# Statistics moved between stages, parts stored one by one, and transfers of sorted blocks issued by ScalarE

### What is the reference?

```python
x = L0_attn_encoding                                  # (4, 1024, 128)
xn = _layernorm(x)
x = x + _L0_attn_ref(xn, R) + _L0_ffn_ref(xn, ...)    # causal attention; 16 experts, top 2, and a shared one
xn = _layernorm(x)
x = x + _L1_attn_ref(xn, ...) + _L1_ffn_ref(xn, ...)
...
# _L1_attn_ref: 16 heads of width 8, no mask
attn = softmax(einsum('bhqd,bhkd->bhqk', q, k) / sqrt(8)); ctx = einsum('bhqk,bhkd->bhqd', attn, v)
...
# _L1_ffn_ref: RMS norm, down to 64, RoPE, 16 causal heads of width 4, up, RMS norm, 8 experts with top 2
hid = silu(einsum('td,edf->tef', t, w1)) * einsum('td,edf->tef', t, w3)
y = einsum('ted,te->td', einsum('tef,efd->ted', hid, w2), gate)
```

### What was edited?

- The statistics of batch b + 2 (load of x, `stats0`, `stats1`, `moments`) leave the window of b and become items of the stretch before it; the rest of the front stays in the window.
- `parts_out` stores all parts of a kind no longer in one item but one part in each; the causal attention's parts get buffers of their own (`parts_c`, in `tmp[3]` and `tmp[4]`), so that `parts_c0` no longer waits for the first kind's stores. The durations given to the scheduler for these stores and for `stack_in` are longer.
- In the window `stack_in(G)` is put in only once the row maxima of group G - 2 have been put in.
- Loads of sorted blocks from the third group on (`sort_in`) and all stores of them (now `sort_store`) are issued by ScalarE instead of SyncE.

```diff
@@ -428,6 +428,7 @@
...
         done = part = 0
+        bring, placed = [], first
         known = tuple(sorted(clocks.items())), first_ready, tuple(landed), tuple(drained[-2:])
...
@@ -451,9 +452,7 @@
...
                         if G + RING < end:
-                            self.add("stack_in", G + RING)
-                        if G % PER == 2 and b + 2 < B:
-                            self.add("x_in", b + 2)
+                            bring.append(G + RING)
                 if G == end - 1:
...
@@ -480,6 +479,7 @@
...
                 self.add("max_rows", G)
+                placed = G
             elif what == "outputs":
...
@@ -487,6 +487,8 @@
...
                 outgoing.append((G, half))
+            while bring and bring[0] <= placed + RING - 1:
+                self.add("stack_in", bring.pop(0))
 
...
@@ -634,6 +636,12 @@
...
         return xT, w.op("SP", ("routes_out", 1, 0), 0.5, at, lands=2.3), at
+
+    def statistics(w, b, given):
+
+        at = w.op("SP", ("x_in", b), 0.5, given, lands=2.5)
+        at = chain(w, "front", b, "DVE", (("stats0", 0.9), ("stats1", 0.9), ("moments", 1.3)), at)
+        w.op("ACT", ("front", b, "moments"), 1.6, at)
 
...
@@ -722,7 +730,7 @@
...
         if b in SORTED:
-            w.op("SP", ("join_out", b), 0.5, joined)
+            joined = w.op("SP", ("join_out", b), 0.5, joined, lands=2.3)
             counted = w.op("POOL", ("count", b), 3.5, routed)
...
@@ -745,7 +753,7 @@
...
             if g + 2 < SORT_GROUPS:
-                ins.append(w.op("SP", ("sort_in", b, g + 2), 0.5, at, ins[-1], lands=2.5))
+                ins.append(w.op("ACT", ("sort_in", b, g + 2), 0.1, turned[-1], ins[-1], lands=2.5))
         users, gates_of = [], {}
...
@@ -765,7 +773,7 @@
...
                 outs.append(w.op("ACT", ("sort_out", b, g), 0.6, downs[-1], last(outs), last(stored, 2)))
-                stored.append(w.op("SP", ("sort_out", b, g), 0.5, outs[-1], last(stored), lands=2.3))
+                stored.append(w.op("ACT", ("sort_store", b, g), 0.1, outs[-1], last(stored), lands=2.3))
             if n == 1 and g + 1 < SORT_GROUPS:
...
@@ -792,17 +800,22 @@
...
         w.op("POOL", ("stage_v", PER * b), 0.6, v)
-        out = w.op("SP", ("parts_out", b, 0), 2.0, three, lands=2.5)
-        near = w.op("SP", ("stack_in", PER * b), 2.7, out, lands=4.0)
-        far = w.op("SP", ("stack_in", PER * b + 1), 2.7, near, lands=5.0)
+        out = w.op("SP", ("parts_out", b, 0, 0), 1.8, one)
+        out = w.op("SP", ("parts_out", b, 0, 1), 1.8, two, out)
+        out = w.op("SP", ("parts_out", b, 0, 2), 3.6, three, out, lands=5.0)
+        near = w.op("SP", ("stack_in", PER * b), 5.0, out, lands=3.5)
+        far = w.op("SP", ("stack_in", PER * b + 1), 5.0, near, lands=5.0)
         vc = do("DVE", "v_c", 0.9, do("PE", "v_c", 1.0, c, closed), var)
...
         tc = do("ACT", "turn_c", 1.1, do("PE", "turn_c", 1.0, rot, vc), two)
-        p0 = do("ACT", "parts_c0", 1.0, tc, out)
+        p0 = do("ACT", "parts_c0", 1.0, tc)
         p1 = do("ACT", "parts_c1", 1.0, do("DVE", "parts_c1", 1.2, p0))
         p2 = do("ACT", "parts_c2", 1.0, do("DVE", "parts_c2", 1.2, p1))
-        w.op("SP", ("stack_in", PER * b + 2), 2.7, w.op("SP", ("parts_out", b, 1), 3.0, p2, far, lands=2.5), lands=4.0)
+        out = w.op("SP", ("parts_out", b, 1, 0), 2.0, p0, near)
+        out = w.op("SP", ("parts_out", b, 1, 1), 2.0, p1, out)
+        out = w.op("SP", ("parts_out", b, 1, 2), 2.0, p2, out, lands=2.5)
+        w.op("SP", ("stack_in", PER * b + 2), 5.0, out, far, lands=4.0)
         taken, at = [tc, qk], None
...
@@ -830,6 +843,7 @@
...
             opening(w, 0, mixed[0], mixed[-1], tiled, None, turned)
+            given = mixed[0]
         else:
...
@@ -837,16 +851,18 @@
...
                 freed = freed[1], freed[1], freed[2], freed[3]
-            _, scattered, closed, _, res = closing(w, b - 1, kept)
+            _, scattered, closed, given, res = closing(w, b - 1, kept)
             for n in SORT_IN.get(b, ()):
...
             opening(w, b, None, None, None, res, closed)
+        if b + 2 < B:
+            statistics(w, b + 2, given)
         w.run(plan)
...
             at = LOADS_OF * plan.mixtures.index((b + 2, 0))
-            *late, turned = front(b + 2)
+            *late, turned = front(b + 2)[FRONT_FIRST.index("normal0"):]
         if b == 0:
...
@@ -932,6 +948,7 @@
...
         parts = [tmp[5 + n // 2][:, n % 2 * HALF:(n % 2 + 1) * HALF].bitcast(BF16) for n in range(2 * PARTS)]
+        parts_c = [tmp[4][:, 0:HALF].bitcast(BF16), tmp[4][:, HALF:].bitcast(BF16), tmp[3][:, 0:HALF].bitcast(BF16)]
         fill = [heads_out[:, n * HALF:(n + 1) * HALF].bitcast(BF16) for n in range(2)]
...
@@ -1196,28 +1213,26 @@
...
 
-            def parts_out(b, kind):
-                if b:
+            def parts_out(b, kind, part):
+                if b and part == 0:
                     last = PER * b - PER + GROUPS * kind + GROUPS - 1
...
                         sp.wait_ge(stack_loaded[G % RING], loaded(G))
-                done = 3 * PARTS * b + (2 * PARTS if kind else 0)
-                for part in range(PARTS):
-                    if kind == 0:
-                        last = part == PARTS - 1
-                        slots = slice(PARTS * part, PARTS * (part + 1) - last), slice(part, PAIRED, PARTS)
-                        for n, scratch in enumerate((scratch_q[0], scratch_k[0])):
-                            sp.wait_ge(s["part_done"], done + 2 * part + n + 1)
-                            to, src = scratch[:, slots[n], :], parts[2 * part + n]
-                            sp.dma_start(to, src.unsqueeze(1).to_broadcast([P, PARTS - last, S])).then_inc(s["parts_stored"], 16)
-                            if last:
-                                sp.dma_start(scratch_rest[n][:, 0, :], src).then_inc(s["parts_stored"], 16)
-                    else:
-                        rows = HEADS * HDC
-                        sp.wait_ge(s["part_done"], done + part + 1)
-                        sp.dma_start(scratch_q[1][:, part, :], parts[part][0:rows, :]).then_inc(s["parts_stored"], 16)
-                        for shift in range(PARTS):
-                            sp.dma_start(scratch_k[1][shift, :, (part - shift) % PARTS, :], parts[part][rows:2 * rows, :]).then_inc(s["parts_stored"], 16)
+                if kind == 0:
+                    last = part == PARTS - 1
+                    slots = slice(PARTS * part, PARTS * (part + 1) - last), slice(part, PAIRED, PARTS)
+                    for n, scratch in enumerate((scratch_q[0], scratch_k[0])):
+                        sp.wait_ge(s["part_done"], 3 * PARTS * b + 2 * part + n + 1)
+                        to, src = scratch[:, slots[n], :], parts[2 * part + n]
+                        sp.dma_start(to, src.unsqueeze(1).to_broadcast([P, PARTS - last, S])).then_inc(s["parts_stored"], 16)
+                        if last:
+                            sp.dma_start(scratch_rest[n][:, 0, :], src).then_inc(s["parts_stored"], 16)
+                else:
+                    rows = HEADS * HDC
+                    sp.wait_ge(s["part_done"], 3 * PARTS * b + 2 * PARTS + part + 1)
+                    sp.dma_start(scratch_q[1][:, part, :], parts_c[part][0:rows, :]).then_inc(s["parts_stored"], 16)
+                    for shift in range(PARTS):
+                        sp.dma_start(scratch_k[1][shift, :, (part - shift) % PARTS, :], parts_c[part][rows:2 * rows, :]).then_inc(s["parts_stored"], 16)
 
...
@@ -1297,14 +1312,9 @@
...
                     sp.wait_ge(s["pv_done"], QUAD0[PER * WINDOW_OF[b]])
-                before = b * SORT_GROUPS + g
-                if before >= 2:
-                    sp.wait_ge(s["sx_psum"], before - 1 if g >= 2 else b * SORT_GROUPS)
+                if b:
+                    sp.wait_ge(s["sx_psum"], b * SORT_GROUPS)
                 sp.dma_start(in_blocks(block_x[g % 2], g), block_rows(sorted_x[b], g)).then_inc(block_loaded[g % 2], 16)
-
-            def sort_out(b, g):
-                sp.wait_ge(s["sy_ready"], b * SORT_GROUPS + g + 1)
-                sp.dma_start(block_rows(sorted_y[b], g), in_blocks(block_y[g % 2], g)).then_inc(block_stored[g % 2], 16)
 
...
@@ -1344,8 +1354,6 @@
...
                     sort_in(*how)
-                elif what == "sort_out":
-                    sort_out(*how)
                 elif what == "bring":
...
@@ -1489,8 +1497,7 @@
...
                         pool.wait_ge(block_stored[n], groups_stored(n, b + 1, 0))
-                    pool.wait_ge(s["turned_ready"], min(WINDOW_OF[b], B - 1) + 1)
-                    pool.wait_ge(s["tc_psum"], min(WINDOW_OF[b], B - 1) + 1)
+                    pool.wait_ge(s["parts_stored"], parts_done(min(WINDOW_OF[b], B - 1), 1))
                     if b:
...
@@ -1746,7 +1753,7 @@
...
                 dve.wait_ge(s["part_done"], done)
-                dve.tensor_tensor(src[:], src[:], parts[(2 * part, 2 * part + 1, part)[which]], ALU.subtract).then_inc(s["left_done"], 1)
```

(20 more changed lines are left out.)

### Where does the old version spend its time?

The page is one execution under the profiler, slowest core; times in us unless marked ns, Lnnn a source line. Parts: engine busy times, 40 slices in busy tenths (PEclk is TensorE's granted clock), DMA queues, the critical chain, the costliest instruction groups (busy, mean ns, idle before and its releaser), DMA issues.

```text
span 1885.2 us, 36828 instructions
## 1 busy us (share of the span) xinstructions
PE 1770.6 (94%) x13861; PEld 812.1 (43%) x13947; DVE 1337.5 (71%) x1896; ACT 1214.3 (64%) x2347; POOL 373.5 (20%) x656
## 2 busy tenths in 40 slices
PE   6988899999999999999989999999879999999999
PEld 3664322345464322344554222354645222354656
DVE  6858698877478898785668898692555898691345
ACT  2352378788661578888541678888845778888721
POOL 2002200000046100000066000000265223300342
PEclk9999899999899999999899999999989899999999
DMA  6234610100053210110154010100174112100131
GB/s 203 70 115 97 181 29 18 30 21 19 25 160 97 63 29 18 30 36 3 36 176 122 11 30 19 32 24 3 55 205 120 30 37 57 47 26 14 45 102 54
DMA packets 97200, 117.23 MB, mean 62 GB/s; under 512 B 13048, under 2 KB 54968, under 8 KB 96768
## 3 DMA queue, kind: packets, MB, share of 16 engines
q1 hardware_dynamic: 93952, 108.58, 20.5%
q0 software_dynamic: 3072, 6.30, 1.2%
HBM read 71.67 MB, written 42.37 MB: 60 GB/s over the span
## 4 chain that ended last, share of the span: by engine, by line
PE 76%; issue 6%; ACT 6%; POOL 4%; DVE 3%; SPq 3%; DMA 2%; another core or an unknown queue 0%; ACTq 0%; POOLq 0%; DVEq 0%
PE ps L2442 21%; PE ps L2412 18%; PE ps L2369 10%; PE ps L2271 4%; PE ps L2312 4%; PE ps L2301 3%; PE ps L2533 3%; ACT prob L2058 2%; PE ps L2356 2%; PE ps L2453 2%; PE ps L2550 1%; PE ps L2185 1%; POOL prob L1406 1%; POOL sorted_x L1469 1%; PE ps L2228 1%
## 5 line engine op out<-in xcount | busy, mean ns | idle before, releaser
L2058 ACT ACTIVATE prob<-ps 128x512 f32<-128x512 f32 (+2 forms) x1104 | 568.6, 585 | 144.6 <-PE ps L2412 104.7
L1831 DVE TENSOR_REDUCE row_max<-ps 128x2 f32<-128x1024 f32 (+3 forms) x512 | 566.3, 1118 | 129.4 <-PE ps L2369 106.2
L2412 PE MATMUL ps<-q_stack,k_stack 80*128 80x512 bf16 (+5 forms) x1706 | 450.8, 368 | 24.9 <-ACT prob L2058 9.9
L1831 DVE TENSOR_REDUCE late_max<-ps 128x2 f32<-128x1024 f32 (+3 forms) x384 | 416.3, 1084 | 62.0 <-PE ps L2369 39.3
L2058 ACT ACTIVATE spread_w<-ps 128x512 f32<-128x512 f32 (+1 forms) x560 | 295.3, 593 | 71.2 <-PE ps L2412 52.7
L2369 PE MATMUL ps<-k_stack,q_stack 64*128 64x512 bf16 (+4 forms) x1792 | 314.1, 366 | 18.1 <-DMA q_stack<-scratch_rest 11.4
L2442 PE MATMUL ps<-prob,v_ones 128*32 128x512 f32 (+3 forms) x3040 | 305.4, 483 | 1.5 <-ACT spread_w L2058 0.5
L2412 PEld LDWEIGHTS ps<-q_stack,k_stack 48*128 48x128 bf16 (+2 forms) x1792 | 121.4, 96 | 342.6 <-ACT prob L2058 155.7
L2369 PEld LDWEIGHTS ps<-k_stack,q_stack 64*128 64x128 bf16 (+1 forms) x1792 | 81.1, 93 | 295.0 <-DVE row_max L1831 101.6
L1991 ACT ACTIVATE prob<-ps 128x512 f32<-128x512 f32 (+1 forms) x86 | 51.3, 596 | 202.1 <-PE ps L2301 201.4
L2442 PE MATMUL ps<-spread_w,v_ones 128*32 128x512 f32 (+2 forms) x1568 | 156.0, 480 | 0.3
(11 more groups left out here) (237 smaller groups left out, 1921.0 us busy)
## 6 DMA issues: line engine op xcount, KB each, us to landing
spread_w<-scratch_r SPq DMA_DIRECT2D x128, 128.0 KB, 2.9
k_stack<-scratch_k SPq DMA_DIRECT2D x32, 256.0 KB, 3.8
q_stack<-scratch_q SPq DMA_DIRECT2D x32, 256.0 KB, 4.7
scratch_q<-tmp SPq DMA_DIRECT2D x8, 768.0 KB
scratch_k<-tmp SPq DMA_DIRECT2D x8, 768.0 KB
k_stack<-scratch_k SPq DMA_DIRECT2D x96, 64.0 KB, 2.2
q_stack<-scratch_q SPq DMA_DIRECT2D x96, 64.0 KB, 2.2
scratch_k<-tmp SPq DMA_DIRECT2D x36, 128.0 KB
```

Source lines behind the costliest of these rows:

```text
L1831: dve.tensor_reduce((nm_late if lo else nm[G % 2])[:, t, j], both, AX_X, ALU.max).then_inc(s["ring_used"], 1)
L2058: act.activation(to, src, ACT.Exp, scale=SCALES[kind_of(G)]).then_inc(s["p_ready"], 1)
L2412: ins[n] = pe.matmul(dst[n][:, to], with_rest(k_stack, G, head)[:, kc * P:(kc + 1) * P], with_rest(q_stack, G, head)[:, lo:hi], start=k == ...
```

### How long did it take before?

| | us |
|---|---|
| median of 3 runs | 1884.86 (1882.41 to 1894.41) |
| the profiled execution, its own time | 1886.99 |
| span in its trace | 1885.2 |
| TensorE matmuls busy | 1770.6 (94% of the span) |
| VectorE, ScalarE, GpSimd busy | 1337.5 (71%), 1214.3 (64%), 373.5 (20%) |
| chain that ended last | TensorE 76%, issue 6%, ScalarE 6%, GpSimd 4%, VectorE 3%, SyncE's issues 3%, DMA 2% |

### What happened to the run time?

New time over old: 0.9885, so faster.

| | before | after |
|---|---|---|
| median, us | 1884.54 (1882.41 to 1894.41, 4 runs) | 1867.82 (1864.66 to 1869.28, 4 runs) |
| span of the profiled execution | 1885.2 | 1866.4 |
| mean granted clock of TensorE | 0.974 | 0.982 |

The ratio is 0.9885, 95% interval 0.9864 to 0.9906: 16.7 us or 1.15% faster, where 8.9 us were forecast.

The account below looks back on a forecast made before the run. The prediction took TensorE to bound the kernel in the windows. Its terms, -5 + 1.5 - 3 - 4 + 1.5 = -9 us, gave 1876 us, range 1862 to 1888.

Parts of the forecast that it names:

- Statistics out of the windows: First two windows: without the square root's two table loads, TensorE's wait of 2.52 us goes, 2 x 2.5 = 5 us off.
- Statistics in the stretches: Stretches: statistics cost VectorE some 3 us and ScalarE 1.5 to 2.8 us each, mostly hidden; +1.5 us in all.
- End of the first stretch: Row maxima's transfers, issued late behind eight stack transfers on SyncE, make TensorE wait 2.99 us; 3 us expected back.
- Fourth stretch: SyncE stands 12.83 us at a sorted-block store; freed of that queue, the stack comes about 4 us earlier: -4 us.
- ScalarE's issues: Middle of the gate chain: ScalarE now issues 30 transfers of sorted blocks, +1.5 us over those stages.
- Stack transfers behind the row maxima: Windows: stacks put behind the row maxima change nothing, since no wait there ends on them.

### Why the direction was right and the size wrong

The main cause of the gain is the clock of TensorE in the first two windows. There the square root of a later batch's statistics needed two ScalarE table loads, TensorE waited 2.5 us for the next exponentials, and behind that wait it worked at 1.2 instead of 2.4 GHz for 17 us in each window. Without the square root the half level at that place lasts 6.8 us. That is 10.2 us less lost to the clock in the two windows, and with the two waits up to 15 us; putting the statistics back into the windows, alone, made these 15.2 us longer.

- **Statistics out of the windows, forecast -5 us: this is the step that failed.** The term was sized by the wait alone, 2 x 2.5 us. The mechanism, two table loads that TensorE waits for, was right; the size was not: the two windows are 17.2 us shorter (290.4 to 279.7 and 288.9 to 282.4), and 12 to 15 of them are this term (17.2 less the 4.9 of the start of window 1, told below; 15.2 by putting it back). The same trace had the rest: TensorE's granted clock was 0.50 from 483 to 500 us. The forecast had the window's mean of 0.96 before it and made no term of it. With the statistics moved alone in the kernel before, the two windows were 14.3 us shorter; with them put back alone in the kernel after, 15.2 us longer, at 8.5 and 11.9 us lost to the clock in them. A square root that nothing uses, put into these two windows of the kernel after, made them 13.8 us longer for two waits of 2.4 us; in the last two windows, which never held statistics, 13.7 us longer. The rest of the gain in window 1 is its start, which the forecast had no term for: before, TensorE came in from a wait of 2.99 us and ran its first 10 us at half clock, 4.9 us lost; now it waits 0.93 us and starts at full clock.
- **Statistics in the stretches, forecast +1.5 us.** Stretches 2 and 3 are 1.9 and 0.7 us longer. With the statistics moved alone in the kernel before they were 4.5 and 4.3 us longer, 4.1 of the latter lost to the clock, and the whole kernel gained 7.0 us, where putting them back cost it some 15 us. What in the rest of the change makes the difference was not tried.
- **End of the first stretch, forecast -3 us for SyncE's late issue of the row maxima.** The stretch is 3.3 us shorter, and by the two traces mostly for this reason: the maxima are copied at the same time (207.8 and 207.7 us), are issued 0.03 instead of 5.2 us later, and TensorE's last wait is 0.93 us, for VectorE, instead of 2.99 us for the transfers. That is 2.1 us; the other 1.2 us are a pause of TensorE of 1.25 us just before it that is gone, which the forecast did not have. But the planner's order moves this end by as much: with all of the change but the statistics SyncE was on time as well, the maxima were copied 2.5 us later (210.3 us), and the stretch was only 0.7 us shorter; with the statistics alone SyncE still held the maxima up (TensorE waited 2.09 us), and it was 3.8 us shorter. So that the whole came to 3 us was in part luck.
- **Fourth stretch, forecast -4 us for parts no longer stuck behind a store of a sorted block.** Right in the end: -3.8 us, TensorE's wait for the stack 8.01 to 1.80 us. With the statistics moved alone the stretch was 0.5 us longer, with all the rest of the change 4.4 us shorter; parts, longer planned times and ScalarE's issues were not tried apart. The forecast had the stack come about 4 us earlier; its transfers start 18.7 us sooner in the stretch, and yet its end moves by 3.8 us only, with TensorE busy for 121.4 against 120.2 us of it. So the number is right, and the size of the step behind it is not.
- **ScalarE's issues, forecast +1.5 us.** Each of the 30 takes 0.37 us; the tail is 0.7 us longer, which is within what it differs by between traces. They were not tried by themselves.
- **Stack transfers behind the row maxima, forecast 0.** Windows 3 and 4 changed by +0.6 and +1.7 us, and 1.7 us more went to the clock in the last; with the rest of the change and the old place of the statistics window 1 was 3.6 us shorter, less than the 4.9 us that its start at full clock gave, and window 2 was 1.6 us longer. Right, as far as stage times tell; it was not tried by itself.

By stages, windows 1 and 2 gained 17.2 us against 5 forecast and the others 1.6 against 4; so the error is in the first, where 15.1 us less went to the clock. The time, 1867.8 us, lies in the range of 1862 to 1888 us, but 8 us below the point of 1876; that it is more than 1% faster had been given a chance of 0.18.

On the table loads, the Trainium skill (page "ScalarE: Activation LUTs", "What ACT_TABLE_LOAD costs") gives about 1283 ns for the load and 1380 ns more of drain for every switch. The trace agrees on the load, 1.28 us each, and shows no such drain: from the start of the first load to the end of the second 2.79 us passed (879.31 to 882.10). On the clock, the Trainium skill (page "TensorE: Matmul & The Clock Gate", section "HAM oscillation — how this bites in real kernels") says that a matmul kernel which keeps waiting pays for the lowered clock after each wait. Its case has waits of some 3 to 5 us. The runs here show more time at half clock behind waits of 2.4 to 2.5 us already, and the measurement decides.

### What carries over to other kernels?

Where TensorE bounds a stage, price a wait of TensorE not by its length but with the granted clock of the 20 us behind it: in this kernel 2.4 to 2.5 us of waiting cost 4 to 10 us of the window. So look through the bounded stages in slices of a few us for granted clocks of 0.50 before summing the terms, look what stood ahead of each, and compare it with the same place in a stage without the wait: not all of the time at half clock need be the wait's. A rare function with a table of its own, such as one square root of 8 columns amid exponentials, belongs in a stage where TensorE is not the bound.

### What did the runs show of the hardware that was not expected?

- A wait of 2.4 to 2.5 us of a TensorE that was busy before and behind it lengthened the time at half clock. In the six traces the last 30 us of a window hold 10.2 to 20.5 us at half clock in all 8 windows with such a wait, and 0 to 6.8 us in all 16 without. Whether the wait also starts the fall is not shown, since 13 of the 16 windows without it fall near the same place. How long the half level lasted differed for the same wait: with the idle square root in windows 1 and 2 it was 6.8 us and later 3.4 in the first, and 20.5 us in the second, with TensorE busy for 20.2 of them. The five executions of that kernel differ too, from 1871.1 us at a mean granted clock of 0.982 to 1880.1 us at 0.978. What sets this length is open.
- The clock also falls without a wait: in window 3 of the kernel after TensorE was busy for 19.44 of the 20 us up to 1289 us at full clock, and then had 0.50 for 3.4 us. The same place of window 1, where it was busy for 11.91 of the 12 us up to 476 us, holds float32 transposes and router logits of 16 columns, but windows 3 and 4 hold none of these and fall as well. What brings the clock down there is open.
